# Ternary rounding on VectorE, and GRU gate inputs kept transposed as a third summand

### What is the reference?

```python
def cell(h, x):                                  # 512 steps, one after the other, h of 512 numbers
    gi = x @ W_ih + b_ih                         # known ahead for all steps
    gh = h @ W_hh + b_hh
    i_r, i_z, i_n = jnp.split(gi, 3, axis=-1)
    h_r, h_z, h_n = jnp.split(gh, 3, axis=-1)
    r = sigmoid(i_r + h_r); z = sigmoid(i_z + h_z)
    n = tanh(i_n + r * h_n)
    h = (1 - z) * n + z * h
x = x + attention(scan(cell, cond_2048, x))      # 16 heads, causal, low-rank q and kv with rotary part
def ternary_quant(w):
    scale = mean(abs(w)) + 1e-8
    return clip(round(w / scale), -1, 1) * scale
x = x + ffn(cond2(x), ternary_quant(W_up), ternary_quant(W_gate), ternary_quant(W_down))
```

### Which lines change?

Three things are altered.

1. The rounding: GpSimd only moves data now. VectorE does half a piece (128 x 256) in each of 97 steps in which it has no other background work (`vector_has_work` is false): one comparison for the new half and one fused comparison and subtraction for the half before.
2. The gate inputs: all twelve chunks of 128 gates are computed with the weights as the stationary operand (128 x 128 outputs), so they come out transposed, in fp32. For r and z, ScalarE copies the eight values of the next step into the first cell of `turn` once in each step (`put_rz`), and VectorE sums three cells by a reduction, where it added two. The one-hot matmuls are gone, and the transposes write to rows of 33 cells. The gate inputs of the later tiles take one chunk in each of 36 steps, where they took 68 steps.
3. The schedule: folding takes four steps for a head where it took three, the sums of absolute weights begin at step 2 where they began at step 20, and the warm-up matmuls wait for the transposes themselves.

```diff
-    ABS_STEP = 20
+    ABS_STEP = 2
-    FOLD_PACE = 3
+    FOLD_PACE = 4
+    TERN_AT = [t for t in range(LIMIT_STEP + 2, T) if not vector_has_work(t)][:2 * NPIECE + 1]
...
 # TensorE
-            def gate_inputs(t):
-                if t > 0:
-                    pe.wait_ge(turned, 3 * t)
-                if t % HALF_P == 0:
-                    pe.wait_ge(gi_rz_done, 2 * (t // HALF_P) + 2)
-                for j in range(4):
-                    pe.matmul(rz_bank[32 * j:32 * j + 2, 0:2 * P], onehot[:, t % HALF_P, :],
-                              rz_in[:, t // HALF_P, j * 2 * P:j * 2 * P + 2 * P], start=True, stop=False,
-                              skip_group_check=True)
...
+            def gate_input(i):
+                tile, m = divmod(i, GC)
+                if i >= GC + 2:
+                    pe.wait_ge(gi_kept, i - GC - 1)
                 for c in range(C):
-                    mm = pe.matmul((rope_bank, s_bank)[m % 2][:, 0:P], w_ih[:, c, RZ + m * P:RZ + m * P + P],
+                    mm = pe.matmul((rope_bank, s_bank)[i % 2][:, 0:P], w_ih[:, c, m * P:m * P + P],
                                    x_t[:, c, tile * P:tile * P + P], start=(c == 0), stop=(c == C - 1))
+                mm.then_inc(gi_mm, 1)
...
-                gate_inputs(t)
                 if t not in busy:
-                    stay_warm(rz_bank[0:1, 2 * P:4 * P], rz_in[:, 0, 0:2 * P], WARM)
+                    if t > 0:
+                        pe.wait_ge(turned, 3 * t)
+                    stay_warm(rz_bank[0:1, 2 * P:4 * P], w_high[:, 0, 0:2 * P], WARM)
                 step(t)
...
 # ScalarE, in each step after the tanh of n
                     put_n(t + 1)
+                    put_rz(t + 1)
+            def put_rz(t):
+                act.activation(turn_cells[:, :, 0], gi_cells[:, :, t], ACT.Copy).then_inc(rz_put, 1)
...
 # VectorE
                 def gate(i, signal):
                     dve.wait_ge(turned, 3 * t + 1 + 2 * i)
-                    dve.tensor_tensor(pre[:, i], turn[:, i, :, 0], turn[:, i, :, 1], ALU.add).then_inc(signal, 1)
+                    dve.tensor_reduce(pre[:, i], turn_sums[i], AX_X, ALU.add).then_inc(signal, 1)
...
-                dve.transpose(flat(turn[:, 0]), rz_bank[:, 0:P]).then_inc(turned, 1)
+                dve.transpose(turn[:, 0, :, 1:33], rz_bank[:, 0:P]).then_inc(turned, 1)
...
+            def ternary(j):
+                if j > 0:
+                    i, half = divmod(j - 1, 2)
+                    at = slice(half * HALF_TW, half * HALF_TW + HALF_TW)
+                    w = i // (NPIECE // 3)
+                    if half == 0 and i >= 2:
+                        dve.wait_ge(tern_stored, 16 * (i - 1))
+                    dve.wait_ge(below_done, j)
+                    dve.scalar_tensor_tensor(tern_piece[i % 2][:, at], raw[:, i % 2, at], limits[:, 0, w:w + 1],
+                                             below[(j - 1) % 2], ALU.is_gt, ALU.subtract).then_inc(tern_done, 1)
+                if j < 2 * NPIECE:
+                    i, half = divmod(j, 2)
...
+                    if half == 0:
+                        dve.wait_ge(ld_raw[i % 2], (NPIECE + i) // 2 * 16 + 16)
+                    dve.tensor_scalar(below[j % 2], raw[:, i % 2, at], limits[:, 1, w:w + 1], None, ALU.is_lt
+                                      ).then_inc(below_done, 1)
...
 # GpSimd
-            def ternary(i):
+            def store_ternary(i):
                 w, n = divmod(i, NPIECE // 3)
-                k = NPIECE + i
-                pool.wait_ge(ld_raw[k % 2], k // 2 * 16 + 16)
-                pool.tensor_scalar(below[:], raw[:, k % 2], limits[:, 1, w:w + 1], None, ALU.is_lt
-                                   ).then_inc(below_done, 1)
-                pool.tensor_scalar(raw[:, k % 2], raw[:, k % 2], limits[:, 0, w:w + 1], None, ALU.is_gt
-                                   ).then_inc(below_done, 1)
...
-                pool.tensor_tensor(tern_piece[:], raw[:, k % 2], below[:], ALU.subtract).then_inc(tern_done, 1)
...
+                pool.wait_ge(tern_done, 2 * i + 2)
+                pool.dma_start(tern_scratch[w, :, n * TW:n * TW + TW], tern_piece[i % 2]).then_inc(tern_stored, 16)
                 if i + 2 < NPIECE:
-                    load_raw(i + 2, k + 2)
+                    load_raw(i + 2, NPIECE + i + 2)
```

More of the change, by code:

```diff
@@ L35 @@
 RZ = 2 * D
+GATES = 3
+GC = GATES * C
 TW = 512
@@ L65 @@
 WARM_MIX = (4, 24, 8, 6)
-TERN_AFTER = (22, 38, NPIECE)
+HALF_TW = TW // 2
 def flat(x):
@@ L153, in recurrence_and_attention @@
     x_t = sb("x_t", [P, C, T])
[L154 to L157, removed]
+    parts_mem = sb("parts_mem", [P, QL + 2 * P])
+    in_bias = sb("in_bias", [P, GC])
+    state_bias = sb("state_bias", [P, GC])
     h0 = sb("h0", [P, C])
@@ L198, in recurrence_and_attention @@
     limits = sb("limits", [P, 2, 3])
-    below = sb("below", [P, TW])
-    tern_piece = sb("tern_piece", [P, TW], F16)
+    abs_out = sb("abs_out", [P, TW])
+    below = [abs_out[:, i * HALF_TW // 2:(i + 1) * HALF_TW // 2].bitcast(F16) for i in range(2)]
+    tern_piece = [abs_out[:, TW // 2:].bitcast(F16), sb("tern_piece", [P, TW], F16)[:]]
     kv_t, k_rot = x_t[:, 0], x_t[:, 1]
@@ L276, in recurrence_and_attention @@
                                                     sem("y_mm"), sem("x1_done"))
-    RZ_STEP = [None] + [5 + 8 * (i - 1) for i in range(1, 2 * NT)]
-    N_STEP = [None] + [RZ_STEP[-1] + 8 + C * (i - 1) for i in range(1, NT)]
-    FOLD_STEP = N_STEP[-1] + C
-    FOLD_PACE = 3
-    ABS_STEP = 20
+    GI_STEP = 3
+    FOLD_STEP = GI_STEP + GC * (NT - 1) + 5
+    FOLD_PACE = 4
+    ABS_STEP = 2
     MIX_STEP, MIX_PACE = FOLD_STEP + FOLD_PACE * NH + 12, 3
@@ L285, in recurrence_and_attention @@
     LIMIT_STEP = ABS_STEP + 2 * NPIECE + 2
+    LIMITS_SET = 3
     START = {start + width: q for q, (start, width) in enumerate(TILES[:-1])}
@@ L297, in recurrence_and_attention, with vector_has_work, pieces_before @@
     parts_at = background()
+    def vector_has_work(t):
+        if any(name in ("copy_o", "normalise", "row_max", "rotate", "add_attention", "sum_blocks")
+               for name, _ in parts_at.get(t, ())):
+            return True
+        head, k = divmod(t - FOLD_STEP, FOLD_PACE)
+        if 0 <= head < NH and k != 1:
+            return True
+        i, k = divmod(t - MIX_STEP, MIX_PACE)
+        if 0 <= i < 2 * C and k == 0:
+            return True
+        return latent_at(t)[1] in (3, 5, 8, 9, 11, 12)
+    TERN_AT = [t for t in range(LIMIT_STEP + 2, T) if not vector_has_work(t)][:2 * NPIECE + 1]
+    assert len(TERN_AT) == 2 * NPIECE + 1
+    tern_at = {t: j for j, t in enumerate(TERN_AT)}
+    def pieces_before(t):
+        return sum(TERN_AT[2 * i + 2] < t for i in range(NPIECE))
+    gi_cells = gate_in[:, 0:2 * C]
+    turn_cells = turn[:].rearrange("p g k s -> p (g k) s")
+    turn_sums = [turn[:, i, :, 0:3] for i in range(2)]
     n_terms = n_bank[:, 0:6 * C].rearrange("p (m s) -> p m s", s=6)
-    N_CONST = 7
+    N_CONST = 4
     N_ATT = 10
@@ L317, in _ @@
             load_wih(0)
-            for i, name in enumerate(("rz_bias", "rz_bias2")):
-                sp.dma_start(bias_rows[:, i], a[name]).then_inc(ld_const, 16)
-            for dst, src in ((ident, "ident"), (onehot, "onehot"), (n_bias, "n_bias"), (h0, "h0"), (hn_bias, "hn_bias")):
+            for dst, src in ((ident, "ident"), (in_bias, "in_bias"), (state_bias, "state_bias"), (h0, "h0")):
                 sp.dma_start(dst[:], a[src]).then_inc(ld_const, 16)
@@ L355, in _ @@
             sp.wait_ge(n_put, T)
+            sp.wait_ge(rz_put, T)
             for w in range(3):
@@ L386, in fold_qk @@
                 if head == 0:
-                    pe.wait_ge(gi_full, 4 * NT)
+                    pe.wait_ge(gi_first, 2)
                 else:
@@ L397, in fold_vo @@
                 if half == 0 and head == 0:
-                    pe.wait_ge(gi_n_done, C * NT)
+                    pe.wait_ge(gi_kept, GC * (NT - 1))
                 elif half == 0:
@@ L615, in stay_warm @@
                 for _ in range(count):
-                    pe.matmul(out, onehot[:, 0, 0:1], moving, start=False, stop=False, skip_group_check=True)
+                    pe.matmul(out, moving[:, 0:1], moving, start=False, stop=False, skip_group_check=True)
             def between(t):
[L620 to L625, removed]
+                if 0 <= (k := t - GI_STEP) < GC * (NT - 1):
+                    gate_input(GC + k)
                 head, k = divmod(t - FOLD_STEP, FOLD_PACE)
@@ L629, in between @@
                         fold_qk(head)
-                    else:
+                    elif k < 3:
                         fold_vo(head, k - 1)
@@ L677, in _ @@
                 pe.wait_ge(ld_wih[c], 16)
[L678 to L682, removed]
-                    if c == C - 1:
[L684 to L692, removed]
+                for g, out in enumerate((q_bank, y_bank, s_bank)):
+                    for k in range(C):
+                        m = g * C + k
```

(140 more changed lines are left out.)

52 lines of the change are left out of this document (11 added, 41 removed).

### What did one profiled run look like?

One profiled execution on the slowest core, in us unless ns is written; L12 is line 12 of the kernel. 1 busy time (PEld: TensorE's weight loads), 2 busy tenths in 40 slices (PEclk: granted clock), 3 DMA queues, 4 the chain that ended last, 5 costly groups with the idle time before them and its releaser, 6 DMA issues. The chain is left out here.

```text
span 1705.4 us, 92153 instructions; the slowest of 8 cores (1694.3 to 1705.4 us)
## 1 busy us (share of the span) xinstructions
PE 1617.8 (95%) x40485; PEld 1205.4 (71%) x40485; DVE 1160.2 (68%) x6391; ACT 529.1 (31%) x2659; POOL 301.5 (18%) x303
## 2 busy tenths in 40 slices
PE   5999999999889999999998999999999999999998
PEld 2666687777656786667766778777877787777777
DVE  3666667776787677677677776777677766666443
ACT  3233344442222332123222332233223332333223
POOL 0000001000799305860066000000000000000000
PEclk9999999999988899689989999999999999999999
DMA  9011114430222101210011000000000000000400
GB/s 276 24 34 47 47 47 125 136 118 4 74 86 67 32 4 31 67 58 4 4 41 46 4 4 4 4 4 4 4 4 4 4 4 4 4 3 4 150 1 14
DMA packets 21095, 68.05 MB, mean 40 GB/s; under 512 B 5074, under 2 KB 7890, under 8 KB 20180
## 3 DMA queue, kind: packets, MB, share of 16 engines
q0 software_dynamic: 9984, 31.47, 6.0%
q1 hardware_dynamic: 10708, 30.68, 5.7%
HBM read 55.32 MB, written 6.82 MB: 36 GB/s over the span
## 5 line engine op out<-in xcount | busy, mean ns | idle before, releaser
L440 PEld LDWEIGHTS bank<-h_parts,late 128*128 128x128 f16 x8192 | 434.1, 96 | 121.3 <-issue 121.3
L440 PE MATMUL bank<-h_parts,late 128*128 128x2 f16 x8192 | 479.3, 165 | 0.0
L443 PE MATMUL bank<-h_parts,late 128*128 128x4 f16 x8192 | 472.6, 165 | 0.0
L443 PEld LDWEIGHTS bank<-h_parts,late 128*128 128x128 f16 x8192 | 439.5, 96 | 0.0
L762 ACT ACTIVATE n_coef<-pre 128x4 f32<-128x4 f32 x512 | 106.9, 209 | 985.0 <-DVE pre L957 985.0
L425 PE MATMUL bank<-late,h_parts 128*2 128x256 f16 x8192 | 329.2, 280 | 36.7 <-DVE h_parts L977 28.6
L963 DVE STREAM_TRANSPOSE turn<-bank 128x128 f32<-128x128 f32 x512 | 162.1, 317 | 265.5 <-PE bank L432 261.2
L432 PE MATMUL bank<-late,h_parts 128*2 128x256 f16 x8192 | 330.6, 282 | 8.3 <-DVE h_parts L982 8.0
L425 PEld LDWEIGHTS bank<-late,h_parts 128*2 128x2 f16 x8192 | 169.2, 83 | 111.1 <-DVE h_parts L977 84.6
L432 PEld LDWEIGHTS bank<-late,h_parts 128*2 128x2 f16 x8192 | 196.9, 86 | 56.7 <-DVE h_parts L982 20.1
L977 DVE TENSOR_TENSOR_SCAN h_parts<-h_coef,h_arg 128x32 f16<-128x32 f32 x512 | 125.0, 244 | 142.0 <-ACT h_arg L766 142.0
(11 more groups left out here) (186 smaller groups left out, 2182.8 us busy)
## 6 DMA issues: line engine op xcount, KB each, us to landing
raw<-in_ffn POOLq DMA_DIRECT2D x96, 256.0 KB, 3.1
fold_in<-in_fold SPq DMA_DIRECT2D x16, 576.0 KB, 4.5
tern_scratch<-tern_piece POOLq DMA_DIRECT2D x48, 128.0 KB, 2.1
late<-tern_scratch SPq DMA_DIRECT2D x3, 2048.0 KB, 15.7
wqk_mem<-in_w_hh SPq DMA_DIRECT2D x4, 768.0 KB, 11.8
wvo_mem<-in_w_ih SPq DMA_DIRECT2D x4, 768.0 KB, 15.9
w_rope_in<-in_w_rope SPq DMA_DIRECT2D x8, 192.0 KB, 5.0
x_t<-in_x_t SPq DMA_DIRECT2D x1, 1024.0 KB, 14.2
```

Source lines behind the costliest of these rows:

```text
L440: pe.matmul(n_terms[:, m, 1:5:2], w_low[:, c, RZ + m * P:RZ + m * P + P], h_parts[:, c, 6:7].to_broadcast([P, 2]), start=(m == 0 and c == ...
L443: mm = pe.matmul(n_terms[:, m, 1:5].rearrange("p (i s) -> p i s", i=2), w_high[:, c, RZ + m * P:RZ + m * P + P], h_parts[:, c, 4:6].unsque ...
```

### What were the times without the change?

| What | Value |
|---|---|
| Time, median of 3 runs | 1706.16 us (1701.21 to 1757.53) |
| Span of the profiled execution, slowest of 8 cores | 1705.4 us (others from 1694.3) |
| TensorE busy | 1617.8 us (95%) |
| VectorE busy | 1160.2 us (68%) |
| ScalarE busy | 529.1 us (31%) |
| GpSimd busy | 301.5 us (18%) |
| Line 957, addition of the two gate parts, 128x4 | 1024 times, mean 180 ns; in a step at 49 us 0.14 us |
| Line 1217, comparison on GpSimd, 128x512 | 48 times, mean 1592 ns |
| Line 1046, reduction on VectorE, 128x192 to 128x1, at 800 us | 0.35 us |

### What happened to the run time?

Faster: a run takes 4.3% less time than it did.

The changed kernel takes 1629.23 us (median of 4 runs), a ratio of 0.9565 to the kernel before, 95% interval [0.9478, 0.9651]. A second set of runs beside the experiments gave 1632.58 us against 1707.28 us, a ratio of 0.9575 [0.9529, 0.9620].

A forecast was written before the change was run, and what follows sets the result against it. The prediction took a 512-step recurrence to set the pace for most of the span, other work filling its gaps. Its terms summed as 1706 - 80 - 14 - 2 + 4 + 18 = 1632 us; it forecast 1630 us, 1603 to 1656.

The forecast's parts named there:

- The main cause: In three stretches of the 512-step recurrence, GpSimd's rounding arithmetic stretches VectorE's small operations, TensorE waits and its clock drops.
- Its size: 76 steps beside GpSimd's rounding fall from 3.84 to 2.79 us each, 292 us becoming 212: a gain of 80 us.
- The rounding on VectorE: In 97 steps two passes of about 0.6 us fit narrowly into 0.68 us idle before the transpose; 4 us added.
- The gate reductions: On every step's path two reductions over 12 elements replace additions of 8, about 0.02 us each: some 18 us added.
- The early gain: From 54 to 252 us, narrower fp32 matmuls in TensorE's gap save about 0.2 us in each of 68 steps: 14 us.
- One-hot matmuls in other steps "give nothing": Outside the early steps, one-hot matmuls run while TensorE waits anyway, so removing them was put at no gain.
- The shorter preparation: Shorter preparation was to give perhaps 2 us.

### Why the prediction came true, and which of its steps missed

The forecast was 1630 us (1603 to 1656; its terms add up to 1632); the kernel takes 1629.23. The main cause was named rightly and nearly sized. That the total came within 1 us is luck: a loss of 21 us that nobody had priced was made up by costs that were priced and didn't come, and by small gains that were put at nothing.

**The main cause, right.** The gain is the end of GpSimd's arithmetic beside the recurrence. With the rounding alone moved to VectorE, and the one-hot matmuls, gate inputs and folding left as they were, the kernel took 1631.23 us against 1707.28, which is the whole gain. With the old rounding's 144 GpSimd instructions put back into the changed kernel for no purpose, it took 1682.63 us (a single run) against 1632.58, and the steps beside them went from 2.8 to 3.66 and 3.91 us. What is slowed are VectorE's instructions with two SBUF operands, and fp32 scalings from SBUF: the scan that makes the new state took 592 ns in place of 224, while a transpose out of PSUM (314 against 316 ns) and a reduction with one SBUF operand (156 against 157) kept their time, and so did a scan with one operand in SBUF and one in PSUM (203 ns). The slowed scalings end with GpSimd's instruction: of 57 beside its arithmetic 31 kept their 0.16 us and 26 took 0.33 to 1.26, of which 23 ended 0.03 us behind the end of one of its instructions (most of the slowed subtractions did not, they ended 0.81 us behind one). The Trainium skill, page "SBUF — State Buffer", section "SBUF: two separate sides", states that VectorE and GpSimd have a shared pair of SBUF ports under an exclusive lock, and that VectorE needs it for a second SBUF operand or in a two-port mode; by that rule just these instructions would wait, and the trace agrees. For the scalings this takes it that they run in such a mode, which no trace shows.

**Its size, nearly right.** 80 us were forecast, from 76 steps at 3.84 us that should fall to 2.79. The rounding alone brought 76 us in the kernel's time and 78 us in steps 128 to 300 (569.6 to 491.4 us, slowest cores); with the whole change those steps gained 86.5 us, so some 8 of them belong to its other parts. Read step by step in the kernel before, 42 of the steps with GpSimd busy stood at the full granted clock and took 3.70 us, the 33 at a lower one 4.13. So about 68 us of the loss was VectorE's stretch itself (75 steps at 0.9 us) and about 14 us the clock that fell behind it (33 steps at 0.43 us); this division is an estimate from those rows.

**The rounding on VectorE, right that it fits, its price too high.** 4 us were added for it. The two passes were put at 0.6 us in an idle time of 0.68; they take 0.75 us from start to end, more than that idle time, and still end 0.13 us before the transpose that would have to wait for them: the first starts 0.10 us before the recorded end of the instruction ahead of it (383.17 + 0.17 against 383.24), and the transpose starts 0.15 us behind TensorE's last matmul of r and z, where it started 0.05 us behind it. In steps 108 to 128 a step with rounding takes 2.75 us and one without 2.745. The price is about 0.

**The gate reductions, wrong.** They were charged with about 0.02 us each, 18 us in all (1024 times 0.02 would be 20), because they read 12 elements where the additions read 8. They take 157 ns, as did the additions without GpSimd beside them (157 ns at 1050 to 1160 us). A step behind step 108 in which nothing else holds it up takes 2.748 us against 2.734, so all that was altered on the path of the gates costs about 0.014 us a step, 7 us in 512 by this estimate, and the reductions' own length has no part in it. The count of elements, 12 for 8, prices nothing here. They also have one SBUF operand where the additions had two, and so would not have been stretched beside GpSimd.

**The early gain, right in size, but half of it lost again.** 14 us were forecast for steps that had waited for wide fp32 matmuls. Steps 0 to 44 gave 6.7 us, and steps 44 to 73 would have given 6.5 us more: with warm-up matmuls in the step of each head's folding that has no other work (one in four) these took 79.7 us, against 86.2 before. In the changed kernel they took 91.6. The one-hot matmuls went from these steps as well, so how much of the gain is due to the narrower matmuls is not shown.

**One-hot matmuls in other steps "give nothing", wrong, and the missing term of the sum.** They, and a folding in three steps for a head without an empty one, kept TensorE busy. In the changed kernel every fourth folding step has no matmul of its own and no warm-up, and TensorE idles 0.81 us in it before the state comes. Behind 12 of the 16 such gaps on the slowest core the granted clock fell from 2.4 to 1.2 GHz: of steps 40 to 115, 20 ran at about half the clock and took 3.96 us, 6 partly (3.46), 49 at the full clock (2.75). Steps 44 to 108 so cost this core 21 us against the kernel before, and the others 6 to 13. With four warm-up matmuls in those 16 steps the kernel took 1609.75 us against 1632.58. The Trainium skill, page "TensorE: Matmul & The Clock Gate", section "What's actually happening", states that a monitor sets the clock by how busy the engine has been; the two runs agree, with 0.79 as the mean clock of the stretch without the filling and 1.00 with it. Which part of the remedy acts, the shorter gap or the added work, was not told apart, and neither was the share of the one-hot matmuls and of the folding's fourth step in the gap. In the other direction, too, the step failed: in steps 128 to 511 the whole change is 8.5 us faster than the rounding alone (median of the cores, 1083.4 against 1091.9 us), most of it in steps in which TensorE has other work, many of them by 0.11 us. The missing one-hot matmuls are the likely reason; they were not taken out alone.

**The shorter preparation**, forecast at 2 us, brought 3.9 us to the first scan.

### What carries over to other kernels?

Where a latency-bound chain on VectorE runs beside GpSimd, compare the same small instruction with GpSimd busy and idle: a 157 ns addition that takes a mean of 315 ns in the three stretches with GpSimd's arithmetic says more than any busy share, and work moved into VectorE's own idle time can be free. When matmuls are taken out of TensorE's idle time, or the work is spread over more steps, look at each step for what keeps the engine busy now, and put warm-up matmuls into the empty ones. When a sum comes true, go through its terms by stage before it is believed: here a cost that was put at 18 us and came to some 7 by estimate, and small gains that nobody had priced, hid a loss of 21 us that wasn't foreseen.

### What did the runs show of the hardware that was not expected?

- A single idle time of 0.81 us in a step of 2.75 us, in a stretch in which TensorE is about 90% busy (190 of 210 us), can be followed by one to four steps at half the clock; 16 such steps came on each core, and it happened after only some of them (12 on the slowest core), more often on some cores than on others (steps 44 to 108 took 189 to 205 us by core). The gap alone doesn't decide it: between steps 474 and 499 of the same kernel TensorE idles 0.77 us in every fifth step, six times, and the granted clock stays at 1.00 on all eight cores.
- Beside GpSimd's arithmetic VectorE's small instructions aren't all slowed a little, but some of them by much: a scaling of 128x8 takes either 0.16 us or 0.33 to 1.26. Their mean in the two stretches, 0.43 us, is the time of none of them.
- From the start of the transpose to the start of the scan that makes n, the changed kernel needs 0.79 us where the one before needed 0.88 (medians of the steps without other work): the scan starts 0.08 us behind the start of the second reduction, and started 0.17 us behind that of the second addition. The time between the end of the last matmuls of r and z and the transpose grew by a little more, from 0.05 us (50.74 and 0.61 to 51.40) to 0.15 us (383.36 and 0.61 to 384.12). It isn't ScalarE's copy, on which the first transpose now depends, that holds it up: the copy ended at 382.81 us, 1.3 us before the transpose. What does was not tried; the transpose also writes to rows of 33 cells now, and its waits stand in another order.
